# Splitting a weight rest between VectorE and GpSimd, and preparing the first queries in two steps

**Trace summary.** How to read it: one execution, slowest core, us unless ns; L and a number is a source line. 1 busy time by engine, 2 the same in 40 slices (tenths; PEclk the granted TensorE clock), 3 DMA queues, 4 the chain that set the end, 5 groups by cost and what they waited for, 6 DMA issues and landing times.

```text
span 345.9 us, 6946 instructions; the slowest of 8 cores (344.5 to 345.9 us)
## 1 busy us (share of the span) xinstructions
PE 329.2 (95%) x2253; PEld 271.5 (78%) x2253; DVE 236.6 (68%) x734; ACT 213.3 (62%) x555; POOL 166.4 (48%) x210
## 2 busy tenths in 40 slices
PE   7979999999999999999999999999999899999993
PEld 2759878797887969779697878877998867758992
DVE  2578889798897988989854015764266687743984
ACT  3256978879788897878955300574434698912430
POOL 0634245268576576756130150049854996411431
PEclk9978999999999999999999999999999999999999
DMA  6369310011010010100000000401263023000000
GB/s 171 117 176 291 145 47 15 18 49 30 2 31 3 0 32 1 33 0 2 33 1 2 1 2 0 153 0 37 86 199 121 4 72 112 2 0 2 2 2 30
DMA packets 6515, 17.51 MB, mean 51 GB/s; under 512 B 1488, under 2 KB 2128, under 8 KB 6096
## 3 DMA queue, kind: packets, MB, share of 16 engines
q1 hardware_dynamic: 6480, 17.07, 16.1%
HBM read 16.81 MB, written 0.26 MB: 49 GB/s over the span
## 4 chain that ended last, share of the span: by engine, by line
PE 80%; DVE 6%; POOL 6%; issue 3%; ACT 3%; DMA 2%; POOLq 0%; DVEq 0%; ACTq 0%
PE bank L358 13%; PE bank L394 11%; PE bank L374 10%; PE bank L323 9%; PE bank L407 8%; PE bank L1569 5%; PE bank L1249 4%; PE bank L1262 3%; PE bank L991 3%; PE bank L346 3%; PE bank L383 2%; PE bank L1019 2%; PE bank L1284 2%; POOL w_a L1138 2%; DMA a_o_t<-in_x_cols 2%
## 5 line engine op out<-in xcount | busy, mean ns | idle before, releaser
L528 ACT ACTIVATE a_probs<-bank,a_nmax 128x256 f32<-128x256 f32 (+3 forms) x128 | 66.7, 528 | 13.1 <-DVE a_nmax L626 10.7
L626 DVE CUSTOM_DVE_ANT_0 bank<-bank,mask_rows 128x256 f32<-128x256 f32 (+3 forms) x128 | 60.9, 509 | 11.4 <-PE bank L358 11.2
L358 PE MATMUL bank<-a_k_t,a_q_t 128*128 128x256 f32 (+2 forms) x256 | 62.7, 353 | 2.2 <-ACT a_probs L528 1.2
L536 ACT COPY a_probs_t<-bank 128x512 f32<-128x512 f32 x64 | 36.5, 587 | 25.3 <-PE bank L374 24.9
L374 PE MATMUL bank<-ident,a_probs 128*128 128x128 f32 x320 | 50.0, 276 | 0.0
L745 POOL TENSOR_TENSOR a_qk<-a_q_cos,a_q_sin 128x320 f32<-128x320 f32 x32 | 27.9, 873 | 39.9 <-DVE a_q_sin L617 39.6
L358 PEld LDWEIGHTS bank<-a_k_t,a_q_t 128*128 128x128 f32 x256 | 39.5, 194 | 5.0 <-issue 2.7
L374 PEld LDWEIGHTS bank<-ident,a_probs 128*128 128x128 f32 x320 | 39.2, 142 | 4.9 <-ACT a_probs L528 1.3
L323 PE MATMUL bank<-a_w_qkv,x_t 128*128 128x384 f32 x192 | 40.5, 350 | 0.4 <-issue 0.4
L394 PE MATMUL bank<-a_probs_t,a_v 128*64 128x512 f32 (+3 forms) x256 | 38.0, 439 | 0.7 <-ACT a_spread L540 0.7
L323 PEld LDWEIGHTS bank<-a_w_qkv,x_t 128*128 128x128 f32 x192 | 33.3, 193 | 1.9 <-issue 0.7
(11 more groups left out here) (174 smaller groups left out, 646.4 us busy)
## 6 DMA issues: line engine op xcount, KB each, us to landing
a_w_raw<-in_w_qkv SPq DMA_DIRECT2D x8, 384.0 KB, 5.8
w_raw<-in_w_experts SPq DMA_DIRECT2D x5, 512.0 KB, 3.4
a_ug_raw<-in_w_ug SPq DMA_DIRECT2D x8, 256.0 KB, 3.0
a_w_out<-in_w_o SPq DMA_DIRECT2D x1, 2048.0 KB, 15.1
raw_room<-in_w_experts SPq DMA_DIRECT2D x4, 512.0 KB, 4.6
down<-in_w_dp SPq DMA_DIRECT2D x1, 1024.0 KB, 8.1
raw_room<-in_w_qk SPq DMA_DIRECT2D x1, 1024.0 KB, 6.1
a_o_t<-in_x_cols SPq DMA_DIRECT2D x1, 512.0 KB, 5.4
```

Source lines behind the costliest of these rows:

```text
L358: mm = pe.matmul(s_bank[c][:, col:col + wide], q_t[:, h, t * P:(t + 1) * P], k_t[m][:, 0:wide], start=(m == 0 and (t, col) == tiles[0]), s ...
L528: e = act.activation(probs[:, h % 2, PROB_AT[t]:PROB_AT[t] + w], s_bank[c][:, col:col + w], ACT.Exp, bias=nmax[:, h % 2, s:s + 1], scale=- ...
L536: act.copy(probs_t[:, h, 512 * c:512 * (c + 1)], t_bank[c][:]).then_inc(taken[c], 1)
L626: m = dve.tensor_tensor_reduce(at, at, mask_rows[:, T - (t + 1) * P:], -1.0, -MASKED, ALU.add, ALU.min, nmax[:, h % 2, s:s + 1])
```

**Timings so far.**

| | before |
|---|---|
| time, median of 3 runs | 348.3 us (348.11 to 348.63) |
| the profiled execution's own time | 347.76 us |
| its span, slowest core | 345.9 us |
| spans of the 8 cores | 344.5 to 345.9 us |
| TensorE busy | 329.2 us (95%) |
| VectorE busy | 236.6 us (68%) |
| ScalarE busy | 213.3 us (62%) |
| GpSimd busy | 166.4 us (48%) |
| chain that ended last: TensorE | 80% |
| the same: VectorE, GpSimd, ScalarE, DMA | 6%, 6%, 3%, 2% |
| the same: GpSimd's rest of the weights, L1138 | 2% |

**Computes.**

```python
x = _layernorm(x + L0_attn(x))   # 32 query heads, 8 key heads of 64, rotary, causal
x = _layernorm(x + L0_ffn(x))    # Hadamard mix, silu(gate) * up, 1024 hidden, down
x = _layernorm(x + L1_attn(x))   # 16 heads of 16, causal
x = _layernorm(x + L1_ffn(x))    # 8 experts, top 2, and a shared one

# L1_attn
q, k, v = split(x @ w_attn, 3)
att = softmax(where(causal, q @ k.T / sqrt(16), -inf))
y = (att @ v) @ w_proj
```

**Change tried.** The rest of the second attention's weights is cut in three: VectorE takes the first two quarters, after its products of units 2 and 3, and GpSimd the other half, after its rest of unit 2; the rest of the router's weights follows unit 4 instead of unit 3. The zeros beside the values (`a1_v`, whose tile now lies further up) are written by GpSimd within the first feed-forward part, between its third early rest of the experts' weights and the root of the second norm, instead of at the start of the attention. The first two groups of queries are made, rounded and joined one at a time, each in a bank of its own.

```diff
@@ first_ffn
+            def rest_a1(eng, n):
+
+                eng.wait_ge(a1_rounded, 1)
+                at = (slice(0, A1_COLS // 4), slice(A1_COLS // 4, A1_COLS // 2), slice(A1_COLS // 2, A1_COLS))[n]
+                eng.tensor_tensor(w_a1[1][:, at], a1_raw[:, at], w_a1[0][:, at].bitcast(F32), ALU.subtract).then_inc(a1_split, 1)
...
-                sp.wait_ge(a1_split, 1)
+                sp.wait_ge(a1_split, 3)
...
-                pe.wait_ge(a1_split, 1)
+                pe.wait_ge(a1_split, 3)
...
                     dve.scalar_tensor_tensor(product[:, u % 2, :], up_bank[u % 2][:], unit_scale[:, u:u + 1],
                                              gated[:, u % 2, :], ALU.mult, ALU.mult).then_inc(product_ready, 1)
+                    if u in (2, 3):
+                        rest_a1(dve, u - 2)
...
                     if u == 2:
-                        pool.wait_ge(a1_rounded, 1)
-                        pool.tensor_tensor(w_a1[1][:], a1_raw[:], w_a1[0][:].bitcast(F32),
-                                           ALU.subtract).then_inc(a1_split, 1)
-                    if u == 3:
+                        rest_a1(pool, 2)
+                    if u == 4:
                         pool.wait_ge(a1_rounded, 2)
...
                     root(pool, n, var_ready, rstd_ready)
                     pool.wait_ge(own_dve, 4 + 2 * n)
                     rest_w2(2 + n)
+                    if n == 0:
+                        pool.memset(a1_v[:, :, :, D1:], 0.0).then_inc(padded, 1)
@@ second_attention
-            v = tmp("v", [P, TT, H1, ROWS1])
+            v = a1_v
...
-            query_bank = (xo_bank, key_bank[1][0])
+            query_bank = (xo_bank, x_bank, key_bank[1][0])
+
+            QUERY_GROUPS = ((0,), (1,), (2, 3))
...
-                def project_queries(pair):
-                    for g in (2 * pair, 2 * pair + 1):
+                def project_queries(n):
+                    for g in QUERY_GROUPS[n]:
...
                 project_queries(0)
+                project_queries(1)
                 project_values(pe, 1)
...
+                    if h == 0:
+                        pe.wait_ge(q_joined, 2)
...
                 round_queries(0)
+                round_queries(1)
                 take_values(1)
...
                 join_queries(0)
+                join_queries(1)
...
-                pool.memset(v[:, :, :, D1:], 0.0).then_inc(padded, 1)
-
                 def single(g, j, n):
 
-                    pool.wait_ge(q_joined, g // 2 + 1)
+                    pool.wait_ge(q_joined, min(g + 1, len(QUERY_GROUPS)))
```

More of the change, by code:

```diff
@@ L923, in build @@
         sb("hidden_room", [P, 2, MT, T])
+        a1_v = sb("a1_v", [P, TT, H1, ROWS1])
+        padded = sem("a1_padded")
         normed1 = sem("a1_normed")
@@ L1182, in second_attention @@
             s_bank, t_bank, pv_bank, misc = bank[0:4], bank[4:6], bank[6], bank[7]
-            own_turned, own_rounded, own_ready, v_ready, padded = (
-                asem(n) for n in ("own_turned", "own_rounded", "own_ready", "v_ready", "padded"))
+            own_turned, own_rounded, own_ready, v_ready = (
+                asem(n) for n in ("own_turned", "own_rounded", "own_ready", "v_ready"))
             queries_done, q_rounded, q_ready, q_joined = (
@@ L1195, in second_attention, with of_groups @@
             x_bank, xo_bank = bank[1], bank[0]
-            query_bank = (xo_bank, key_bank[1][0])
+            query_bank = (xo_bank, x_bank, key_bank[1][0])
+            QUERY_GROUPS = ((0,), (1,), (2, 3))
+            def of_groups(n):
+                return slice(QUERY_GROUPS[n][0], QUERY_GROUPS[n][-1] + 1), slice(0, TO)
             def wide_rinv(g):
@@ L1230, in project_queries @@
                                 pe.wait_ge(own_ready, 1)
-                            mm = pe.matmul(by_group(query_bank[pair])[:, g % 2, :], w_query(s, kc, g), xo_t[m][:, kc, :],
+                            mm = pe.matmul(by_group(query_bank[n])[:, g - QUERY_GROUPS[n][0], :], w_query(s, kc, g), xo_t[m][:, kc, :],
                                            start=(s, m, kc) == terms_by_weight[0], stop=(s, m, kc) == terms_by_weight[-1])
@@ L1279, in pv @@
                         if g == 0:
-                            pe.wait_ge(q_joined, PAIRS)
+                            pe.wait_ge(q_joined, len(QUERY_GROUPS))
                         after(pe, o_ready, g)
@@ L1292, in tensor @@
                 pe.wait_ge(k_ready, PAIRS + 1)
-                project_queries(1)
+                project_queries(2)
                 for h in range(H1 - 1):
@@ L1335, in scalar, with round_queries @@
                 act.copy(xo_t[0][:].rearrange("p k t -> p (k t)"), xo_bank[:]).then_inc(own_rounded, 1)
-                def round_queries(pair):
-                    act.wait_ge(queries_done, pair + 1)
-                    act.activation(signed[:, 2 * pair:2 * pair + 2, :], by_group(query_bank[pair]), ACT.Copy,
+                def round_queries(n):
+                    act.wait_ge(queries_done, n + 1)
+                    act.activation(signed[:, *of_groups(n)], by_group(query_bank[n])[:, 0:len(QUERY_GROUPS[n])], ACT.Copy,
                                    scale=rest_rows[:, 1:2]).then_inc(q_rounded, 1)
@@ L1379, in scalar @@
                     if h == 0:
-                        round_queries(1)
+                        round_queries(2)
                     take_turned(h)
@@ L1395, in vector, with join_queries @@
                 rest_keys(dve, 0, 1)
[L1397 to L1400, removed]
+                def join_queries(n):
+                    dve.wait_ge(q_rounded, n + 1)
+                    dve.scalar_tensor_tensor(q_s[:, *of_groups(n)], by_group(query_bank[n])[:, 0:len(QUERY_GROUPS[n])], rest_rows[:, 0:1],
+                                             signed[:, *of_groups(n)].bitcast(F32), ALU.mult, ALU.add).then_inc(q_joined, 1)
                 def maxima(h):
@@ L1434, in vector @@
                     if h == 0:
-                        join_queries(1)
+                        join_queries(2)
                     if h == 2:
@@ L1550, in tensor @@
                 pe.wait_ge(w2_split, W2_STEPS)
-                pe.wait_ge(a1_split, 2)
+                pe.wait_ge(a1_split, 4)
                 pe.wait_ge(x_rounded, 1)
```

**Forecast.** The prediction took TensorE, busy 95% of the span, as the bound and its waits as winnable: 0.7 us plus 1.4, less perhaps 0.1, about 2.0 us in sum, giving 346.3 us, between 345.6 and 347.3.

**Effect.** Faster: a run takes 0.53% less time than it did.

The kernel now takes 345.96 us (median of 7 runs) where the kernel before took 348.11 us (median of 7): ratio 0.9947, 95% interval 0.9933 to 0.9961, so 1.4 to 2.3 us less. One of the seven took 389.47 us, with the cores of one die at a granted clock of 0.81 to 0.87; such executions are left out of every ratio and comparison here. The profiled execution took 345.55 us, with spans of 341.0 to 343.7 us over the cores.

The account below looks back on a forecast made before the run.

Parts of the forecast that it names:

- the split: Hidden units 3 to 7: halving GpSimd's weight rest ends TensorE's 0.72 us idle before unit 7; gain 0.7 us.
- the second term: Before the first scores: earlier padding and queries of one group let scores follow the values directly; gain 1.4 us.
- the way to the slower side: VectorE and GpSimd slow each other, quarters hold up units 3 and 4, padding delays the root; 349.2 us, slower 0.04.
- Padding and queries: Between values and first scores: ScalarE starts keys about 1 us earlier, first single ready before 267.5; gain 1.4 us.
- The padding before the root: On GpSimd before the second norm's root: 0.96 us of padding just fits a 1.08 us wait; may cost 0.1 us.
- Nothing given back behind it: Attention after the first scores: TensorE-fed, nothing tied to an earlier time, so the gain of about 2.0 us reaches the end.

**Why the prediction was right in the time and wrong in one step.**

The prediction was 346.3 us, as a sum of 0.7 us from the split, 1.4 from the padding and the queries, and up to 0.1 against. The measured gain is 1.4 to 2.3 us, and the time of 345.96 lies in the range. The main cause is the second term alone: with the padding put forward and the queries in two steps, but without the split, the kernel took 346.05 us, and the stretch from the last transposes of the norm to the first scores fell from 7.47 to 5.81 us. That the time still came out within 0.4 us of the forecast is in part luck: without the 0.7 us of the split the same sum gives 347.0 us, which the range holds as well, and the missing 0.7 was made up by a larger second term (1.65), by a cost of 0.1 that did not come, and for the rest by differences in what the change does not touch, such as the time before, 348.11 us over seven runs where the forecast started from 348.3.

- **The split, forecast as 0.7 us: this step failed.** It said that VectorE's idle time around units 3 and 4 of the eight hidden units would mostly take in two quarters of the weight rest, of about 0.94 us each. The size was not at fault, as a quarter alone took 0.81 us; the overlap was. The first quarter met a GpSimd pass near its end and took 1.13 us. The second met GpSimd's half, which had started 0.17 us ahead of it, stood for its 2.95 us and took 3.47. The product of unit 4 came late, and TensorE was idle 0.71 us before unit 6 in place of 0.72 before unit 7. With the split alone the kernel took 347.76 us, a ratio of 0.9999 to before. That the collision and not the length of the quarters did it is shown by two runs: with GpSimd's half held back until VectorE was done, the quarter took 0.81 us and the kernel 344.7; with the half cut in two instructions, the quarter ended 0.69 us after the first of them. The collision was named in the prediction only as the way to the slower side, with a time of 349.2 us. That is about the time before, 348.3, and the padding's 0.96, so the collision had no price of its own. It did happen; its cost was no more than the gain that it ate. With GpSimd's half held back the split did pay: the stretch from unit 2 to the last transposes of the norm, 34.88 us before and 34.80 after, took 33.87.
- **Padding and queries, forecast as 1.4 us: the mechanism held, the size was 1.65.** GpSimd's first head of queries was ready before TensorE ended the values, and the scores followed directly. The forecast read TensorE's idle field, 1.49 us; the start of the values to the start of the scores shrank from 3.01 to 1.36 us. The two parts had to come together: the padding alone gained 0.59 us of the stretch, the queries in two steps alone 0.27. While either gate stands, ScalarE waits at it and the other hardly shows.
- **The padding before the root, forecast as up to 0.1 us: it cost nothing.** The padding ended at 258.97, and the root still waited 0.19 us for the variance.
- **Nothing given back behind it: held.** From the first scores to the end the cores took 76.97 us before and 76.92 after.

The Trainium skill, in "SBUF — State Buffer", section "SBUF: two separate sides", describes VectorE and GpSimd as taking turns at a shared pair of ports: a VectorE operation with two SBUF inputs against a GpSimd operation that reads SBUF, the first to start holding it for the whole instruction. By that rule the quarter would begin only after GpSimd's half; the traces agree (3.47 us beside a half of 2.95, 2.09 beside a first piece of 1.57, 0.81 alone). The runs here show who stands and how long, not through which port.

What stays open: part of the difference between the two profiled spans lies before unit 2, in work that is the same in both. Over the eight profiled executions, the experiments among them, which all share that work, a core started unit 2 anywhere from 223.0 to 226.6 us; why is not known.

**What to carry to other kernels.**

When an elementwise pass with both operands in SBUF is split between VectorE and GpSimd, look for the place where the two pieces meet: order them with a wait, or cut GpSimd's piece so that VectorE's turn comes soon. Here one wait of 1.03 us on GpSimd turned a gain of nothing into 0.93 us, and cutting GpSimd's half in two gained the same in that stretch. And where a late step waits at two gates in a row, price them together: the first one removed alone mostly shows the second.

**What the runs showed of the hardware.**

- A VectorE subtraction of 640 columns with both inputs in SBUF took 0.81 us with GpSimd idle, 2.09 beside a GpSimd pass of 640 columns and 3.47 beside one of 1280. When it met the last part of a pass of 512 columns it took 1.13. Each time it ended 0.68 to 0.69 us after that pass, on every core of the four kernels with the split. The turn went over between two GpSimd instructions standing back to back: the next GpSimd pass took 1.89 us instead of 1.30 in one case, 2.16 instead of 1.57 in the other.
- VectorE's product pass, which has one input in PSUM, kept its 0.75 us beside the same GpSimd half (started at 234.67, within the half from 233.99 to 236.94, when GpSimd was held back). That the place of the inputs decides rests on this comparison; no run moved the subtraction's inputs.
- An idle field of 0.71 us on TensorE cost 0.95. Units 2 to 7 took 18.05 us with that one wait (238.07 + 5.86 - 225.88) and 17.10 with GpSimd's half held back, without a wait. The rows of this stretch, 24 matmuls in 5.86 us, 48 in 11.48 and 72 in 17.10, come to 0.234 us for each matmul and 0.24 us once for each row: that 0.24 is what 0.95 has over 0.71, and I take it for the modelled end of a row's last matmul, which reaches into the wait behind it. So a wait's price is better read from starts than from idle fields.
